# Attention scores from row strips of keys, with paired score banks and single banks for transposes and z

**Profile.** How to read it: one execution, slowest core, us unless ns; L and a number is a source line. 1 busy time by engine, 2 the same in 40 slices (tenths; PEclk the granted TensorE clock), 3 DMA queues, 4 the chain that set the end, 5 groups by cost and what they waited for, 6 DMA issues and landing times.

```text
span 1313.0 us, 24107 instructions
## 1 busy us (share of the span) xinstructions
PE 1127.0 (86%) x7685; PEld 1011.0 (77%) x7685; DVE 759.5 (58%) x2073; ACT 519.0 (40%) x1099; POOL 475.6 (36%) x482
## 2 busy tenths in 40 slices
PE   1867999998999998998999999987924899999990
PEld 0655997986887886886887888775814899999990
DVE  4188364748557757757566665557341455555554
ACT  0433645554454454454345345332202233333330
POOL 5470223435445535535435524625430121221120
PEclk9878999989899989999789889886555899999995
DMA  9401000000000000000000000000018511111138
GB/s 183 98 21 45 11 1 9 1 13 18 8 10 19 10 10 19 9 14 15 7 9 15 13 7 5 17 2 13 14 49 210 150 37 41 40 39 42 39 92 233
DMA packets 62944, 52.19 MB, mean 40 GB/s; under 512 B 29071, under 2 KB 57220, under 8 KB 62869
## 3 DMA queue, kind: packets, MB, share of 16 engines
q1 hardware_dynamic: 42003, 35.90, 10.9%
q0 software_dynamic: 11024, 12.83, 3.7%
q10 hardware_dynamic: 9842, 2.57, 1.1%
HBM read 32.69 MB, written 18.48 MB: 39 GB/s over the span
## 4 chain that ended last, share of the span: by engine, by line
PE 41%; issue 17%; POOL 13%; DMA 7%; DVE 3%; ACT 1%; POOLq 0%; DVEq 0%; SPq 0%
PE bank L1565 10%; PE bank L1577 7%; POOL score L744 5%; PE bank L1513 5%; POOL xs_d L754 5%; PE bank L1533 3%; PE bank L1385 3%; PE bank L1431 3%; PE bank L1500 3%; DMA r_d<-h_keep 2%; DMA y_d<-y_row,xt 2%; POOL k2bd L770 2%; PE bank L1422 2%; PE bank L1536 1%; PE bank L1551 1%
## 5 line engine op out<-in xcount | busy, mean ns | idle before, releaser
L744 POOL TENSOR_TENSOR score<-score,smax 96x384 f32<-96x384 f32 x192 | 158.1, 827 | 195.4 <-DVE smax L1184 193.7
L1513 PE MATMUL bank<-v,eT 96*96 96x65 f32 (+1 forms) x1536 | 166.2, 248 | 0.0
L1565 PE MATMUL bank<-xT,w_now 96*128 96x128 f32 (+1 forms) x1296 | 158.9, 280 | 3.2 <-DVE w_now L480 1.8
L1513 PEld LDWEIGHTS bank<-v,eT 96*96 96x96 f32 x1536 | 159.5, 178 | 0.9
L1565 PEld LDWEIGHTS bank<-xT,w_now 96*128 96x128 f32 (+1 forms) x1296 | 156.9, 196 | 4.0 <-DVE xT L1275 4.0
L931 ACT COPY eT<-bank 96x384 f32<-96x384 f32 x192 | 91.2, 475 | 159.7 <-PE bank L1500 157.5
L804 POOL DMA_INDIRECT y_d<-y_row,xt x54 | 51.9, 961 | 245.9 <-DVE y_row L1298 245.9
L1500 PEld LDWEIGHTS bank<-ident,score 96*96 96x96 f32 x768 | 80.3, 133 | 74.4 <-ACT score L935 53.2
L1500 PE MATMUL bank<-ident,score 96*96 96x96 f32 x768 | 103.8, 260 | 29.5 <-ACT score L935 29.3
L1577 PE MATMUL bank<-w_now,hidT 128*128 128x192 f32 x648 | 117.6, 333 | 0.0
L935 ACT ACTIVATE score<-score 96x384 f32<-96x384 f32 x192 | 100.3, 522 | 33.6 <-POOL score L744 33.5
(11 more groups left out here) (239 smaller groups left out, 2127.0 us busy)
## 6 DMA issues: line engine op xcount, KB each, us to landing
experts_w<-in_L_ffn_w SPq DMA_DIRECT2D x16, 576.0 KB
xt<-xs_d SPq DMA_DIRECT2D x54, 97.0 KB, 1.9
r_d<-h_keep SPq DMA_DIRECT2D x8, 279.0 KB
txt_d<-txt_h SPq DMA_DIRECT2D x22, 84.0 KB, 1.7
h_in<-txt_d SPq DMA_DIRECT2D x8, 231.0 KB
last_r<-r_d SPq DMA_DIRECT2D x3, 576.0 KB, 7.1
last_ya<-y_d SPq DMA_DIRECT2D x3, 576.0 KB, 8.8
last_yb<-y_d SPq DMA_DIRECT2D x3, 576.0 KB, 7.6
```

Of the source, the lines that this page charges most:

```text
L744: pool.tensor_tensor(score[:, at], score[:, at], smax[:, at].unsqueeze(2).broadcast_to([SL, UH, SL]), ALU.subtract).then_inc(s["shifted"], 1)
L1513: ins = pe.matmul(z_bank[k % 2][0:SL, h * w:(h + 1) * w], eT[:, k % 2, h * SL:(h + 1) * SL], v[:, g, u * UH + h, :], start=True, stop=True)
L1565: ins = pe.matmul(banks[2 + h][:, j * 128:(j + 1) * 128], w1_now[0:HALF + c, p % 2, c, first:first + 128], xT[0:HALF + c, p % 2, c, :], st ...
```

**Starting point.**

- median of 3 runs: 1315.22 us (1310.74 to 1332.49)
- the profiled execution's own time: 1314.9 us
- its span: 1313.0 us
- granted TensorE clock, mean of the span: 0.892
- TensorE matmul busy: 1127.0 us, 86%
- VectorE busy: 759.5 us, 58%
- ScalarE busy: 519.0 us, 40%
- GpSimd busy: 475.6 us, 36%
- scores of a, L1422: 384 matmuls: 84.3 us busy
- scores of b, L1431: 256 matmuls: 88.9 us busy
- the k2bd spread of GpSimd, L770, 400 to 740 us: 4 times, mean 4025 ns
- the k2bd spreads of ScalarE, L921, 400 to 740 us: 24 times, mean 604 ns

**Task.**

```python
# first attention ("a"): 12 heads of 64, causal
scores = jnp.einsum('bqhe,bkhe->bhqk', q, k) / math.sqrt(64)
scores = jnp.where(causal[None, None], scores, -jnp.inf)
pattern = jax.nn.softmax(scores, axis=-1)
z = jnp.einsum('bhqk,bkhe->bqhe', pattern, v)
h = h + jnp.einsum('bqhe,hed->bqd', z, W_O) + b_O
# second attention ("b"): 12 heads of 16, on h after a layer norm
att = jax.nn.softmax(jnp.einsum('bhqd,bhkd->bhqk', q, k) * 16 ** (-0.5), axis=-1)
o = jnp.einsum('bhqk,bhkd->bhqd', att, v).transpose(0, 2, 1, 3).reshape(B, S, D)
x = x + o @ proj_w + proj_b
# then for each row: layer norm, gate, the top 2 of 8 experts (192 -> 768 -> 192), weighted sum
```

**Modification.** The block-diagonal keys kbd and k2bd are gone, and with them the spreading on GpSimd and ScalarE. The keys are kept as they come out of the projection (kT, k2T). For a, the two heads of 64 in a column block are multiplied from rows 0 to 63 and 64 to 127, one matmul of 96 columns for each head. For b, a strip of 32 rows holds two heads; q2T is stored twice, with the rows of the odd or of the even head set to zero by a scale of parity, so that each head is one matmul of 32 rows and 96 columns. The two strips of a pair write to the two banks of s_pair0 or s_pair1, and VectorE reads both banks in one addition. The transposed weights have one bank instead of two, and z has one bank instead of two; TensorE now waits until the unit before has been copied or divided out of it.

```diff
@@ -184,7 +184,15 @@
         def sem(name):
             return ctx.enter_context(nc.semaphore(name))
 
-        banks = [ctx.enter_context(nc.psum_tensor(f"bank{k}", [128, 512], F32)) for k in range(8)]
+        def psum(name, shape):
+            return ctx.enter_context(nc.psum_tensor(name, shape, F32))
+
+        first_banks = [psum(f"bank{k}", [128, 512]) for k in range(2)]
+        s_pair0 = psum("s_pair0", [128, 2, 512])
+        middle_banks = [psum(f"bank{k}", [128, 512]) for k in range(4, 6)]
+        s_pair1 = psum("s_pair1", [128, 2, 512])
+        s_pairs = [s_pair0, s_pair1]
+        banks = first_banks + [s_pair0[:, k] for k in range(2)] + middle_banks + [s_pair1[:, k] for k in range(2)]
 
 
         ident = sb("ident", [128, 128])
...
+        head_rows, parity = sb("head_rows", [HALF, HEADS // SIXES]), sb("parity", [HALF, 2])
         neg_half = sb("neg_half", [SL, G])
         from_end = sb("from_end", [SL, E])
         dest0 = sb("dest0", [SL, G, TOPK])
         h_in = sb("h_in", [SL, G, D])
         nT = sb("nT", [HALF + 1, 2, GT])
         v1 = sb("v1", [SL, G, HEADS, DH1 + 1])
-        k2bd = sb("k2bd", [HALF, HEADS, G, SL])
         v2 = sb("v2", [SL, G, HEADS, DH2 + 1])
         runsum = sb("runsum", [SL, E])
         lns = [{"stats": sb(f"ln{k}_stats", [SL, G, 6]), "mv": sb(f"ln{k}_mv", [SL, G, 2]),
...
@@ -245,11 +252,11 @@
         whole_scope.close()
 
         scope[0] = weights_scope
-        kbd = sb("kbd", [128, PAIRS, G, 2, SL])
+        kT = sb("kT", [128, PAIRS, GT])
         nT_lo = sb("nT_lo", [HALF, 2, GT])
         n0 = sb("n0", [SL, G, D])
 
-        filler = sb("filler", [128, 4 * KP + KP // 128 * D + 2 * KP + 4 * D - PAIRS * G * 2 * SL - 2 * GT - G * D])
+        filler = sb("filler", [128, 4 * KP + KP // 128 * D + 2 * KP + 4 * D - PAIRS * GT - 2 * GT - G * D])
...
@@ -296,7 +303,7 @@
         yT = sb("yT", [HALF, 2, GT])
         h2T = sb("h2T", [HALF, 2, GT])
         qT = sb("qT", [128, PAIRS, GT])
-        q2T = sb("q2T", [HALF, SIXES, GT])
+        q2T, k2T = sb("q2T", [HALF, 2, SIXES, GT]), sb("k2T", [HALF, SIXES, GT])
         score = sb("score", [SL, 4, UH, SL])
         smax = sb("smax", [SL, 4, UH])
         eT = sb("eT", [SL, 2, UH * SL])
...
@@ -350,8 +357,8 @@
             for n in ("stats", "mv", "var", "rstd", "norm"):
                 s[f"ln{k}_{n}"] = sem(f"ln{k}_{n}")
 
-        s_bank, t_bank, z_bank = banks[2:4], banks[4:6], banks[6:8]
-        g_bank = banks[0:2] + z_bank
+        t_bank, z_bank = banks[4], banks[5]
+        g_bank = banks[0:2] + [t_bank, z_bank]
 
         def patch_source(k):
 
...
@@ -690,12 +697,13 @@
             pool.tensor_tensor(low.bitcast(F32R), bias, high, ALU.subtract).then_inc(s["weights_split"], 1)
             pool.wait_ge(s["weights_split"], 1)
             link(pool.memset(h_in[:], 0.0))
-            link(pool.memset(kbd[:], 0.0))
-            link(pool.memset(head_rows[:], 1.0))
+            link(pool.memset(head_rows[:], DH2 ** -0.5))
             link(pool.affine_select(out=head_rows[:], in_=head_rows[:], compare_op=ALU.is_ge, fill=0.0, base=0,
                                     pattern=[[-DH2, HEADS // SIXES]], channel_multiplier=1))
             link(pool.affine_select(out=head_rows[:], in_=head_rows[:], compare_op=ALU.is_ge, fill=0.0, base=DH2 - 1,
                                     pattern=[[DH2, HEADS // SIXES]], channel_multiplier=-1))
+            link(pool.tensor_tensor(parity[:], head_rows[:, 0:2], head_rows[:, 2:4], ALU.add))
+            link(pool.tensor_tensor(parity[:], parity[:], head_rows[:, 4:6], ALU.add))
             link(pool.memset(causal[:], 0.0))
             link(pool.affine_select(out=causal[:], in_=causal[:], compare_op=ALU.is_ge, fill=NEG, base=0,
                                     pattern=[[0, UH], [-1, SL]], channel_multiplier=1))
@@ -763,12 +771,6 @@
                         pool.tensor_tensor(h_keep[:, g], x2[:, g], h_keep[:, g], ALU.add).then_inc(s["r_ready"], 1)
 
             def body(b):
-                if b.has_b:
-
-                    evacuated(pool, b, "k2", 0)
-                    wide_k = [HALF, HEADS // SIXES, GT]
-                    pool.tensor_tensor(k2bd[:, 0:HEADS // SIXES].rearrange("p h g t -> p h (g t)"), eT[:, 0, :].unsqueeze(1).broadcast_to(wide_k),
-                                       head_rows[:].unsqueeze(2).broadcast_to(wide_k), ALU.mult).then_inc(s["k2_placed0"], 1)
                 if b.has_n:
                     power(0, b.i + 1)
                 for step in range(b.steps + 1):
...
@@ -893,42 +895,29 @@
                         act.activation(qT[:, k, :], bank[:, 0:GT], ACT.Identity, bias=bq[:, k:k + 1], scale=DH1 ** -0.5).then_inc(free, 1)
                     elif what == "k":
                         bank, free = filled(act, b, *label)
-                        for j in range(2):
-                            ins = act.activation(kbd[64 * j:64 * j + 64, k, :, j, :], bank[64 * j:64 * j + 64, 0:GT].rearrange("p (g t) -> p g t", g=G),
-                                                 ACT.Identity, bias=bk[64 * j:64 * j + 64, k:k + 1])
-                        ins.then_inc(free, 1)
+                        act.activation(kT[:, k, :], bank[:, 0:GT], ACT.Identity, bias=bk[:, k:k + 1]).then_inc(free, 1)
                     elif what == "v":
                         bank, free = filled(act, b, *label)
                         act.copy(v1[:, label[1], 6 * k:6 * k + 6, 0:DH1], bank[0:SL, 0:6 * DH1].rearrange("p (h e) -> p h e", h=6)).then_inc(free, 1)
                     elif what == "q2":
                         bank, free = filled(act, b, *label)
-                        act.mul(q2T[:, k, :], bank[0:HALF, 0:GT], DH2 ** -0.5).then_inc(free, 1)
+                        for par in range(2):
+                            ins = act.mul(q2T[:, par, k, :], bank[0:HALF, 0:GT], parity[:, par:par + 1])
+                        ins.then_inc(free, 1)
                     elif what == "k2":
                         bank, free = filled(act, b, *label)
 
-
-                        act.copy(eT[:, k, :], bank[0:HALF, 0:GT]).then_inc(free, 1)
+                        act.copy(k2T[:, k, :], bank[0:HALF, 0:GT]).then_inc(free, 1)
                     elif what == "v2":
                         bank, free = filled(act, b, *label)
                         act.copy(v2[:, 2 * k:2 * k + 2, :, 0:DH2].rearrange("p g h e -> p (g h) e"),
                                  bank[0:SL, 0:2 * D].rearrange("p (h e) -> p h e", e=DH2)).then_inc(free, 1)
                 for step in range(b.steps):
-                    if b.has_b and step < 3:
-
-                        if step == 0:
-                            evacuated(act, b, "k2", 1)
-                        for j in range(2 * step, 2 * step + 2):
-                            ins = act.mul(k2bd[:, HEADS // SIXES + j].rearrange("p g t -> p (g t)"), eT[:, 1, :], head_rows[:, j:j + 1])
-                        if step != 1:
-
-                            ins.then_inc(s[f"k2_placed{1 + step // 2}"], 1)
                     k = step - LAG_T
-                    if k == 0 and b.has_b:
-                        act.wait_ge(s["k2_placed0"], b.i)
                     if 0 <= k < len(b.units):
                         act.wait_ge(s["et_done"], b.units_before + k + 1)
                         at_least(act, s["pv_done"], b.units_before + k - 1)
-                        act.copy(eT[:, k % 2, :], t_bank[k % 2][0:SL, 0:UH * SL]).then_inc(s["et_out"], 1)
+                        act.copy(eT[:, k % 2, :], t_bank[0:SL, 0:UH * SL]).then_inc(s["et_out"], 1)
                     k = step - LAG_T + 1
                     if 0 <= k < len(b.units):
                         act.wait_ge(s["shifted"], b.units_before + k + 1)
@@ -1178,8 +1167,8 @@
                         kind, g, u = b.units[k]
                         dve.wait_ge(s["score_done"], b.units_before + k + 1)
                         at_least(dve, s["et_done"], b.units_before + k - 3)
-                        dve.tensor_tensor(score[:, k % 4].rearrange("p a b -> p (a b)"), s_bank[k % 2][0:SL, 0:UH * SL],
-                                          (causal if kind == "a" else padded)[:].rearrange("p a b -> p (a b)"), ALU.add).then_inc(s["score_out"], 1)
+                        dve.tensor_tensor(score[:, k % 4].rearrange("p (r j) t -> p r (j t)", r=2), s_pairs[k % 2][0:SL, :, 0:2 * SL],
+                                          (causal if kind == "a" else padded)[:].rearrange("p (r j) t -> p r (j t)", r=2), ALU.add).then_inc(s["score_out"], 1)
                         dve.wait_ge(s["score_out"], b.units_before + k + 1)
                         dve.tensor_reduce(smax[:, k % 4], score[:, k % 4], AX.X, ALU.max).then_inc(s["smax_done"], 1)
                     k = step - LAG_PV
@@ -1187,7 +1176,7 @@
 
                         kind, g, u = b.units[k]
                         w = DH1 if kind == "a" else DH2
-                        z = z_bank[k % 2][0:SL, 0:UH * (w + 1)].rearrange("p (h e) -> p h e", h=UH)
```

(58 more changed lines are left out.)

**Predicted.** The prediction took GpSimd to bound the scatter steps and TensorE the others, with VectorE 85% busy there. From 1315 us it took 27 for strips, added 12 for single banks and took 2 for earlier body starts: 1298 us, range 1272 to 1325.

**Outcome.** The kernel now needs 3.1% more time.

The changed kernel took 1351.62 us (median of 4 runs, 1350.52 to 1355.93), the kernel before 1312.98 us on the same chip. The ratio is 1.0308, with a 95% interval of 1.0268 to 1.0348: slower by about 39 us, outside the range of 1272 to 1325 us that was predicted.

The account below looks back on a forecast made before the run.

Parts of the forecast that it names:

- the idle time of the scatter steps: Steps that also scatter routed rows: GpSimd sets the pace, TensorE idles 0.6 us in 4; some 56 of 192 units gain nothing.
- The term for the clock: TensorE's clock throughout the kernel: the forecast sum names no change of it and gives it no time.
- The strips' gain: Scores in non-scatter steps: side-by-side strips save 0.3 us per unit, 41 us over 136 units; VectorE caps this near 27 us.
- The single banks: One bank for z ties each product with the values to VectorE's division of the unit before: 12 us taken back.
- The other side: Over 136 units, strips not overlapping, switching 0.1 us a unit, single banks 0.1 us more: 27 us, 1342 us; slower 0.07.

**Why the prediction was wrong.**

**The main cause.** The changed kernel runs its units at half of TensorE's clock for about 27 us (20 to 31) close behind the start of the units of every body. In the seven bodies that hold the attention the mean granted clock fell from 0.94 to 0.84, which is 78 us at half clock before and 223 us after, and those bodies grew from 652.6 to 697.4 us, 44.8 us for a measured loss of 39 us. TensorE was busy for 47.3 us more in them (664.1 for 616.8) and idle for 2.5 us less, so the loss is slower work and not waiting. At full clock the two kernels need nearly the same: six units with their projections took 13.26 us before and 13.08 us after. By one profile of each kernel, the strips account for 20.1 of the 44.8 us; which part of the rest of the change accounts for the other 24.7 us is open.

**What the clock does.** At the start of the units TensorE's next scores wait for VectorE's addition and maximum (1.1 us a unit), and the first transposes wait for exp. The new scores need only 0.51 us of TensorE, so it was idle for 2.6 of 6 us in the body shown (1.7 to 2.7 in the seven), where it had been idle for 1.6. The clock (full is 2.4 GHz, half 1.2) fell at the second set of transposes, and a product with the values that takes 0.65 to 0.74 us at full clock took 1.34. From there TensorE was busy without a gap and the clock still stayed at half for 27 us, until the first output projection (4.1 us of 192-column matmuls, at that clock) had run. The kernel before kept its clock through this stretch in four of seven bodies; in the other three it lost it late, 16 to 21 us behind the start of the units instead of 3.5 to 6.3, and had it back after 10 to 17 us, at the same projection. The Trainium skill, "TensorE: Matmul & The Clock Gate", section "A second HAM failure mode: psum-queue depth-cycling", describes a kernel whose clock goes up and down because TensorE pauses briefly between groups of matmuls; the early falls of this trace agree, with 1.32 us as the longest of the pauses before the one shown.

**How far it is shown.** Four more matmuls that nobody reads, 0.65 us behind the scores of each of the first eight units, took the changed kernel to 1.005 of the time before (it has 1.031 itself, and 1.030 with its strips in the other order, measured beside this one) and the clock of its seven bodies from 0.84 to 0.92. No body lost its clock early any more. The same addition took the kernel before to 0.976, but there only 5.0 of the 20.2 us that its profile got shorter lie in the seven bodies. With the strips replaced by matmuls over all rows and everything else kept (a variant for timing, since its scores mix the heads), the seven bodies were 20.1 us shorter though the scores took 0.17 us a unit more, at a clock of 0.91. So the strips act through the clock. The rest keeps that variant at 1340.6 us, 1.014 of the time before and 1.025 of its four shortest executions, and was not separated; single banks alone, on the old scores, gave 1.002 (0.996 to 1.009). That idle time at the start makes the clock fall early is supported by the filled kernel, but the idle time is not the whole rule: two bodies of the kernel before with the same 1.6 of 6 us idle parted, one fell and one did not, and the filled kernel still fell late in three of seven bodies after a start without any idle time. Swapping the order of the strips was meant to vary the idle time alone and left it as it was. A lower weight of matmuls of few rows was not seen in those bodies, since added matmuls over 32 rows held the clock at 0.98 there; behind those bodies they did not bring the gain that matmuls over 96 rows brought.

**The step that failed.** The sum was made of durations at full clock, with the clock taken to stay as it was, although its mean before was 0.892. The prediction had the idle time of the scatter steps in front of it, called those steps paced by GpSimd with nothing to gain, and did not ask what happens to TensorE's clock when it has still less to do there. The term for the clock, put at nothing without a reason, turned out as about 145 us more at half clock.

**The strips' gain was mis-sized as well.** The prediction gave 0.3 us a unit if strips run side by side, capped it at 0.2 us for VectorE's sake, and took off 27 us over 136 units. Strips do run faster: the scores went from 0.65 to 0.71 us to 0.51 us, and were as short with the strips in either order. Of this 0.14 to 0.20 us, the transposes took back 0.05 us and the products with the values about 0.1 us, so 0.03 us a unit was left, by estimate 4 us over 136 units. With matmuls over all rows in place of the strips, transposes and products had their old 0.33 and 0.65 us again, so this is the price of standing between strips; in a kernel where only the added matmuls were over 32 rows, two switches cost about 0.3 us. The Trainium skill, "TensorEngine Tiling (Array Packing)", section "Key Properties", says that a change of the tiling mode drains TensorE; the traces agree. Each unit switches twice.

**The single banks.** The prediction added 12 us for them. Alone they cost 0.2%, 3 us, with an interval that holds zero, and 11.1 us of waits for z.

**The other side.** The way to a slower kernel was named as strips that do not overlap, with 0.1 us a unit for switching and as much for the single banks, 27 us for 1342 us. The switching was of the order named (0.15 us a unit), but the strips did run faster than matmuls over all rows, the single banks cost little, and the time of 1351.6 us came by the clock, which the prediction did not name at all.

**What to carry to other kernels.**

Where TensorE waits for others in part of a loop, a cheaper matmul there buys nothing and may take the clock away from the work behind it: before counting a gain, look at the granted clock of the stretch, whether some rounds of the loop already lose it, and behind which piece of work it comes back. Matmuls that nobody reads, put into such idle time, are a quick test for it, and here they made the old kernel 2.4% faster; read the gain by stages, since most of it lay in another stage than the one aimed at. Strips of one unit between matmuls over the whole array gave next to nothing here, 0.03 us a unit, since the two switches took back most of what the strips saved. Longer runs of strips would switch less often, but were not tried.

**What was not expected of the hardware.**

- At half clock, TensorE busy for 27.00 of 27.00 us did not bring the clock back. In every body of the traces, before, after and with added work, a half-clock stretch of 10 us or more in the units ended at the first output projection, whether it had begun 4 or 20 us behind the start of the units.
- The kernel before held its full clock in one body with 1.6 of 6 us idle at the start of the units and lost it late in another with the same; the changed kernel fell early in all seven, with 1.7 to 2.7 of 6 us idle.
- Four matmuls of 96 columns over strips took 0.51 us against 0.68 us over all rows, whether neighbours in the queue used the same strip or different ones.
